# Rwkv mixer: denominators scanned first, a seeded reciprocal, and four products on GpSimd

## The chip, the cores and the metric

The kernel runs on one core of a Trainium2 chip. The metric is the device time of one execution in microseconds (us); several executions are timed and their median is given. A profile is one execution, recorded by the hardware profiler.

## What is computed

A decoder of four blocks; x has 4 sequences of 256 tokens with 128 features. Each block adds to x an attention of its own kind, a cross attention and a feed-forward part, and normalises x after each of the three. The change touches one of these twelve stages, block 2's attention, an RWKV mixer:

```
def _wkv(w, u, k, v):
    wn = -jnp.exp(w)
    def step(carry, kv):
        aa, bb, pp = carry
        kt, vt = kv
        ww = u + kt
        p = jnp.maximum(pp, ww)
        e1 = jnp.exp(pp - p)
        e2 = jnp.exp(ww - p)
        y = (e1 * aa + e2 * vt) / (e1 * bb + e2)
        ww2 = pp + wn
        p2 = jnp.maximum(ww2, kt)
        e1b = jnp.exp(ww2 - p2)
        e2b = jnp.exp(kt - p2)
        return ((e1b * aa + e2b * vt, e1b * bb + e2b, p2), y)
...
xs = jnp.pad(x, ((0, 0), (1, 0), (0, 0)))[:, :-1]
xk = x * time_mix_k + xs * (1.0 - time_mix_k)
...
rwkv = jax.nn.sigmoid(r) * _wkv(w, u, k, v)
return jnp.einsum('btc,dc->btd', rwkv, Wo)
```

k, v and r are products of the mixed x with Wk, Wv and Wr.

## The kernel before

The program is twelve stages, one behind the other, each a block with an instruction list written out by hand for every engine: SyncE (DMA issues), GpSimd, TensorE, ScalarE and VectorE. Engines wait for one another by counters; an engine works its list in order. Between two stages all engines meet. `rwkv_mixer` is stage 7. All its tensors but x_tok have features on the 128 partitions and the 4 x 256 tokens along the free dimension, 1024 elements of float32, and the whole work of a step is one instruction over all of them, except the scans and the end of the stage, which go sequence by sequence (`for b in range(B)`, 256 elements each).

The stage begins with the norm of the stage before (class `Entry`: statistics, `norm_root` on ScalarE, `norm_rstd` and the normalised `x_tok` on VectorE, transposes to `x_feat`). VectorE then mixes neighbours into `xm`; TensorE multiplies `xm` with three matrices, into PSUM, for k, v and r. VectorE copies k, ScalarE copies v, and `er` = exp(-r) is taken straight from PSUM. The running maximum `pp` is a scan along time on VectorE; e1b, e2b, e1 and e2 are differences on VectorE that ScalarE turns into exponentials in place. Numerators `aa` and denominators `bb` are scans (L1988, L1990). Then y is formed: `num` = e1 aa + e2 v (L1994, L1996, L1998) and `den` = (e1 bb + e2)(1 + er) (L1995, L1999, L2002), since sigmoid(r) = 1 / (1 + exp(-r)). Sequence by sequence VectorE takes the reciprocal of `den` (L2005) and multiplies (L2007); TensorE waits for each of these (`gated`) and multiplies with Wo (L1930), and VectorE adds the halves to x_tok (L2012). GpSimd fills three columns at the start and does nothing else.

The stage behind, a cross attention, opens with the same norm on VectorE (L146 to L164), four memsets on GpSimd, and on TensorE and ScalarE the projection of keys with its casts (L967, L973, L1156), behind which ScalarE takes the root.

Of the kernel before, what the change touches and what calls it, by code (L numbers as in the profile page):

```python
# [1869 lines left out]
def rwkv_mixer(core, w):  # L1870
# [5 lines left out]


    nc, ps, x_tok, x_feat = core.nc, core.ps, core.x_tok, core.x_feat
    names = "own own_act k_ready v_ready r_ready mixed taken y_ready expo gated filled".split()
    sig = {n: core.counter("rw_" + n) for n in names}  # L1880
    loaded = core.counter("rw_loaded")
    with ExitStack() as ctx:
        def sb(name, shape, dt=FP32):
            return core.tensor(ctx, "rw_" + name, shape, dt)

        mats = sb("mats", [P, 4, P])
        cols = sb("cols", [P, 5])
# [7 lines left out]
        er = sb("er", [P, B, S])  # L1895
        num, den = sb("num", [P, B, S]), sb("den", [P, B, S])

        def banks(n):
            return ps[:, n:n + 2, :].rearrange("p n (b s) -> p (n b) s", s=S)

        entry = yield [(mats[:, :, :], w["mats"], loaded), (cols[:, :], w["cols"], loaded)]
        with nc.Block(no_gpsimd_drain=True) as block:
            @block.sync
            def _(sp):
                entry.on_sync(sp)

            @block.gpsimd
            def _(pool):
# [26 lines left out]
            @block.scalar  # L1935
            def _(act):
                entry.on_scalar(act)
                act.wait_ge(*loaded(32))
                act.activation(wn[:, :], cols[:, 3:4], ACT.Exp).then_inc(sig["own_act"].sem, 1)
                act.wait_ge(*sig["own_act"](1))  # L1940
                act.mul(wn[:, :], wn[:, :], -1.0).then_inc(sig["own_act"].sem, 1)
                act.wait_ge(*sig["v_ready"](1))
                act.copy(v[:, :, :], banks(2)).then_inc(sig["taken"].sem, 1)
                act.wait_ge(*sig["r_ready"](1))
                act.activation(er[:, :, :], banks(4), ACT.Exp, scale=-1.0).then_inc(sig["taken"].sem, 1)
                for n, e in enumerate((e1b, e2b, e1, e2)):
                    act.wait_ge(*sig["expo"](n + 1))
                    act.activation(e[:, :, :], e[:, :, :], ACT.Exp).then_inc(sig["own_act"].sem, 1)

            @block.vector  # L1950
            def _(dve):
# [3 lines left out]
                own = Steps(sig["own"])  # L1955
# [9 lines left out]
                own.done(dve.tensor_copy(k[:, :, :], banks(0)))  # L1965
                dve.wait_ge(*own.last())
                dve.wait_ge(*sig["filled"](3))
                dve.wait_ge(*sig["own_act"](2))
# [5 lines left out]
                old, new = pp[:, :, 0:S], pp[:, :, 1:S + 1]  # L1974
                dve.scalar_tensor_tensor(e1b[:, :, :], old, wn[:, 0:1], new, ALU.add, ALU.subtract)\
                   .then_inc(sig["expo"].sem, 1)
                dve.tensor_tensor(e2b[:, :, :], k[:, :, :], new, ALU.subtract).then_inc(sig["expo"].sem, 1)
                own.done(dve.tensor_tensor(top[:, :, :], old, uk[:, :, :], ALU.max))
                dve.wait_ge(*own.last())
                dve.tensor_tensor(e1[:, :, :], old, top[:, :, :], ALU.subtract).then_inc(sig["expo"].sem, 1)  # L1980
                dve.tensor_tensor(e2[:, :, :], uk[:, :, :], top[:, :, :], ALU.subtract).then_inc(sig["expo"].sem, 1)
                dve.wait_ge(*sig["taken"](1))
                dve.wait_ge(*sig["own_act"](4))
                dve.wait_ge(*sig["expo"](4))
                own.done(dve.tensor_tensor(top[:, :, :], e2b[:, :, :], v[:, :, :], ALU.mult))
                dve.wait_ge(*own.last())
# [5 lines left out]
                dve.wait_ge(*sig["own_act"](6))  # L1992
# [982 lines left out]
```

## Time and profile before

| what | us |
|---|---|
| median of 3 runs | 1395.37 (1394.93 to 1399.35) |
| the profiled execution, its own time | 1394.05 |
| its span, first to last instruction | 1391.9 |
| TensorE busy | 1182.3 |
| VectorE busy | 908.3 |
| ScalarE busy | 523.1 |
| GpSimd busy | 225.6 |
| this stage's VectorE work from the copy of k (810.83) to the end of the second addition to x (845.26) | 34.43, of which VectorE is busy 33.02 |

The span begins with the first and ends with the last instruction; 2.15 us of the profiled execution's time lie outside it. Busy shares are means over twelve stages with different limits, so they don't say what limits this one.

### The profile page before, as it was taken

To read this page: it belongs to the slowest core of one execution; us is meant where nothing else is said; L and a number is where in the kernel's file an instruction comes from. 1 tells how busy PE (TensorE), PEld (TensorE's weight loads), DVE (VectorE), ACT (ScalarE), POOL (GpSimd) and SP (SyncE) were. 2 spreads that over 40 slices of the span, in tenths; PEclk is the share of its full clock that TensorE was granted. 3 is DMA by queue.
4 is the path that set the end of the run, shared out by engine and by line. 5 is a ranking of instruction groups with operands and counts; after the bars stand their busy time and mean duration, and the time that the engine had idled before them with its cause. 6 is when DMAs were issued, how large, how long until landed. Compare 5 with 4: busy or idle time off the path is not lost. (4 is left out here: it accounts for less than half of the span.)

```text
span 1391.9 us, 21043 instructions
## 1 busy us (share of the span) xinstructions
PE 1182.3 (85%) x8007; PEld 671.0 (48%) x8026; DVE 908.3 (65%) x1695; ACT 523.1 (38%) x845; POOL 225.6 (16%) x147
## 2 busy tenths in 40 slices
PE   5799998956767668899899936999999699999997
PEld 4345665322223225333677614446666345667664
DVE  3776667679999996554522297765457746776445
ACT  1464322552333333344333322553227544443221
POOL 0100000118888881000000001000000120000000
PEclk8799999887888888999999967899999999999999
DMA  2711111203444542600111005301110100000110
GB/s 60 158 26 32 31 37 54 81 19 121 151 165 140 174 141 76 114 2 1 40 46 31 24 0 109 74 1 41 40 52 1 45 21 2 2 2 25 29 40 27
DMA packets 62054, 77.74 MB, mean 56 GB/s; under 512 B 6705, under 2 KB 50361, under 8 KB 61954
## 3 DMA queue, kind: packets, MB, share of 16 engines
q1 hardware_dynamic: 61954, 76.40, 19.6%
q8 instruction: 64, 1.05, 0.3%
q14 instruction: 36, 0.29, 0.1%
HBM read 66.16 MB, written 10.22 MB: 55 GB/s over the span
## 5 line engine op out<-in xcount | busy, mean ns | idle before, releaser
L2506 POOL TENSOR_TENSOR mb_dbu<-mb_du,mb_b_row 128x1024 f32<-128x1024 f32 x64 | 149.3, 2355 | 85.4 <-DVE mb_du L2741 60.3
L2606 PE MATMUL ps<-mb_hc,ident 128*128 128x512 f32 x192 | 111.3, 711 | 59.9 <-DVE mb_hc L2775 59.9
L1253 DVE TENSOR_REDUCE sa_mx<-ps 128x4 f32<-128x1024 f32 x96 | 116.5, 1222 | 68.3 <-PE ps L1050 67.4
L1506 DVE TENSOR_TENSOR ff_hid<-ff_gate,ps 128x512 f32<-128x512 f32 x104 | 71.3, 687 | 114.5 <-PE ps L1455 97.0
L1180 ACT ACTIVATE sa_probs<-ps 128x1024 f32<-128x1024 f32 x96 | 98.3, 1024 | 102.0 <-PE ps L1085 102.0
L1493 ACT ACTIVATE ff_gate<-ps 128x512 f32<-128x512 f32 x104 | 61.9, 597 | 192.4 <-PE ps L1451 192.4
L2696 ACT ACTIVATE ps<-mb_delta,mb_a 128x1020 f32<-128x1020 f32 x64 | 71.1, 1111 | 141.2 <-DVE ps L2768 141.2
L2768 DVE TENSOR_TENSOR_SCAN ps<-ps,mb_dbu 128x1024 f32<-128x1024 f32 x48 | 110.3, 2298 | 6.2
L1467 PEld LDWEIGHTS ps<-ff_ring,ff_hid 128*128 128x128 f32 x832 | 100.6, 192 | 23.4 <-issue 23.4
L1451 PE MATMUL ps<-x_feat,ff_ring 128*128 128x512 f32 x208 | 107.6, 599 | 0.1
L1455 PE MATMUL ps<-x_feat,ff_ring 128*128 128x512 f32 x208 | 107.1, 597 | 0.0
L1467 PE MATMUL ps<-ff_ring,ff_hid 128*128 128x128 f32 x832 | 100.8, 275 | 0.0
L2606 PEld LDWEIGHTS ps<-mb_hc,ident 128*128 128x128 f32 x192 | 38.3, 213 | 121.2 <-DVE mb_hc L2775 84.3
L1393 DVE SCALAR_TENSOR_TENSOR x_tok<-ps,ff_wt,x_tok 128x128 f32<-128x128 f32 x280 | 75.5, 343 | 8.6 <-PE ps L1467 4.0
L1393 DVE SCALAR_TENSOR_TENSOR x_tok<-ps,ne_wt,x_tok 128x128 f32<-128x128 f32 x64 | 17.3, 342 | 87.5 <-PE ps L1619 87.5
L1680 ACT ACTIVATE ne_relu<-ps,ne_b 128x512 f32<-128x512 f32 x64 | 44.0, 688 | 68.3 <-PE ps L1602 68.3
L1619 PEld LDWEIGHTS ps<-ne_ring,ne_relu 128*128 128x128 f32 x512 | 62.0, 192 | 14.8 <-issue 14.8
L1455 PEld LDWEIGHTS ps<-x_feat,ff_ring 128*128 128x128 f32 x208 | 39.8, 191 | 50.4 <-issue 49.3
L1103 PE MATMUL ps<-sa_probs,sa_blocks 128*32 128x256 f32 x768 | 63.0, 400 | 0.0
L1602 PE MATMUL ps<-ne_normed,ne_ring 128*128 128x512 f32 x128 | 62.0, 609 | 0.4 <-DVE ne_normed L1694 0.4
L1619 PE MATMUL ps<-ne_ring,ne_relu 128*128 128x128 f32 x512 | 62.2, 275 | 0.0
L1103 PE MATMUL ps<-sa_probs,sa_ones 128*32 128x256 f32 x768 | 60.0, 385 | 0.0
(354 smaller groups left out, 1995.6 us busy)
## 6 DMA issues: line engine op xcount, KB each, us to landing
mb_b_row<-L1a_bc SPq DMA_DIRECT2D x32, 512.0 KB, 4.9
mb_c_row<-L1a_bc SPq DMA_DIRECT2D x32, 512.0 KB, 4.0
ne_ring<-in_L1f_mats SPq DMA_DIRECT2D x8, 512.0 KB, 3.5
ff_ring<-in_L0f_units SPq DMA_DIRECT2D x18, 192.0 KB, 2.4
ff_ring<-in_L3f_units SPq DMA_DIRECT2D x18, 192.0 KB, 2.4
ff_ring<-in_L2f_units SPq DMA_DIRECT2D x16, 192.0 KB, 2.4
sa_rows<-L0x_copies SPq DMA_DIRECT2D x12, 192.0 KB, 4.1
sa_rows<-L1x_copies SPq DMA_DIRECT2D x12, 192.0 KB, 4.1
```

The source lines that it names most:

```text
L1103: last = pe.matmul(ps[h * WIDE:(h + 1) * WIDE, PS_MIX, sums * S:(sums + 1) * S], weights, probs[:, u % 2, h // 2, h % 2, t, :], start=g == ...
L1180: act.activation(probs[:, u % 2, p, :, :, :].rearrange("p a t q -> p a (t q)"), ps[:, PS_SC:PS_SC + 2, :], ACT.Exp, scale=SCALE).then_inc( ...
L1253: dve.tensor_reduce(mx[:, u % 2, 2 * p:2 * p + 2, :].rearrange("p a t -> p (a t)"), ps[:, 2 * p:2 * p + 2, :].rearrange("p a (t k) -> p (a ...
L1393: return dve.scalar_tensor_tensor(own, product, self.wt[:, t, e:e + 1], own, ALU.mult, ALU.add)
L1451: pe.matmul(ps[:, GATE + h, :], ring[:, s, 0:P], cols, start=True, stop=True)\
L1455: pe.matmul(ps[:, UP + h, :], ring[:, s, P:2 * P], cols, start=True, stop=True)\
L1467: last = pe.matmul(ps[:, OUT + 2 * (e % 2) + h, t * P:(t + 1) * P], hid[:, n % 2, h, t * P:(t + 1) * P], ring[:, n % SLOTS, 2 * P:3 * P], ...
L1506: dve.tensor_tensor(hid[:, n % 2, h, :], gate[:, n % 2, h, :], ps[:, UP + h, :], ALU.mult)\
L1619: last = pe.matmul(ps[:, out_bank(i, h), t * P:(t + 1) * P], relu[:, n % 2, h, t * P:(t + 1) * P], ring[:, e % 2, 1, u, :], start=u == t = ...
L2506: pool.tensor_tensor(dbu[:, k % INPUTS, :], du[:, n // N, h, :], b_row[:, n % 2, :], ALU.mult)\
L2606: last = pe.matmul(ps[:, 4 + 2 * h + n, :], core.ident[:, :], hc[:, i % 2, n * HALF:(n + 1) * HALF], start=False, stop=k // 2 % N == N - 1)
L2768: dve.tensor_tensor_scan(way(scan(k), r), way(decay(k), r), way(dbu[:, k % INPUTS, :], r), 0.0, ALU.mult, ALU.add).then_inc(sig["scanned"] ...
```

## The change

The denominators are scanned first, and their chain is brought to its end before the numerators' scans begin. sigmoid(r) is written as exp(min(r, 0)) / (1 + exp(-|r|)): `cap` is the upper factor and goes into the numerator, `room` the exponential below and goes into the denominator. The reciprocal instruction goes; instead ScalarE makes `seed` = exp(-ln(den)), and VectorE refines it: num seed (den seed - 2), which is minus the quotient, so that x is got by a subtraction. u + k moves from VectorE to ScalarE. Four products move to GpSimd or are new there: `uv` = e2b v, `vg` = v cap, `e1g` = e1 cap, `vg` = e2 vg; the second and third are new, because the gate is multiplied into the numerator's parts. There are 18 more counters, and the next stage's GpSimd clears them.

```diff
@@ GpSimd
                 pool.memset(bb[:, :, 0:1], 0.0).then_inc(sig["filled"].sem, 1)
+                pool.wait_ge(*sig["v_taken"](1))
+                pool.wait_ge(*sig["e2b_ready"](1))
+                pool.tensor_tensor(uv[:, :, :], e2b[:, :, :], v[:, :, :], ALU.mult).then_inc(sig["in_ready"].sem, 1)
+                pool.wait_ge(*sig["capped"](2))
+                pool.tensor_tensor(vg[:, :, :], v[:, :, :], cap[:, :, :], ALU.mult).then_inc(sig["in_gated"].sem, 1)
+                pool.wait_ge(*sig["tops_ready"](1))
+                pool.tensor_tensor(e1g[:, :, :], e1[:, :, :], cap[:, :, :], ALU.mult).then_inc(sig["own_gated"].sem, 1)
+                pool.wait_ge(*sig["tops_ready"](2))
+                pool.wait_ge(*sig["in_gated"](1))
+                pool.tensor_tensor(vg[:, :, :], e2[:, :, :], vg[:, :, :], ALU.mult).then_inc(sig["fresh_gated"].sem, 1)
@@ ScalarE
+                act.wait_ge(*sig["k_taken"](1))
+                act.activation(uk[:, :, :], k[:, :, :], ACT.Identity, bias=cols[:, 4:5]).then_inc(sig["uk_taken"].sem, 1)
...
-                act.activation(er[:, :, :], banks(4), ACT.Exp, scale=-1.0).then_inc(sig["taken"].sem, 1)
-                for n, e in enumerate((e1b, e2b, e1, e2)):
-                    act.wait_ge(*sig["expo"](n + 1))
-                    act.activation(e[:, :, :], e[:, :, :], ACT.Exp).then_inc(sig["own_act"].sem, 1)
+                act.activation(room[:, :, :], banks(4), ACT.Abs).then_inc(sig["r_taken"].sem, 1)
+                act.activation(cap[:, :, :], banks(4), ACT.Relu, scale=-1.0).then_inc(sig["capped"].sem, 1)
...
+                act.wait_ge(*sig["capped"](1))
+                act.activation(cap[:, :, :], cap[:, :, :], ACT.Exp, scale=-1.0).then_inc(sig["capped"].sem, 1)
+                for n, e in enumerate((e1, e2)):
+                    act.wait_ge(*sig["tops_made"](n + 1))
+                    act.activation(e[:, :, :], e[:, :, :], ACT.Exp).then_inc(sig["tops_ready"].sem, 1)
+                act.wait_ge(*sig["r_taken"](1))
+                act.activation(room[:, :, :], room[:, :, :], ACT.Exp, scale=-1.0).then_inc(sig["rooms_ready"].sem, 1)
+                act.wait_ge(*sig["den_made"](1))
+                act.activation(seed[:, :, :], den[:, :, :], ACT.Ln).then_inc(sig["log_ready"].sem, 1)
+                act.wait_ge(*sig["log_ready"](1))
+                act.activation(seed[:, :, :], seed[:, :, :], ACT.Exp, scale=-1.0).then_inc(sig["seed_ready"].sem, 1)
@@ VectorE
-                own.done(dve.tensor_scalar(uk[:, :, :], k[:, :, :], cols[:, 4:5], None, ALU.add))
...
-                own.done(dve.tensor_tensor(top[:, :, :], e2b[:, :, :], v[:, :, :], ALU.mult))
-                dve.wait_ge(*own.last())
                 for b in range(B):
-                    own.done(dve.tensor_tensor_scan(aa[:, b, 1:S + 1], e1b[:, b, :], top[:, b, :], 0.0,
-                                                    ALU.mult, ALU.add))
                     own.done(dve.tensor_tensor_scan(bb[:, b, 1:S + 1], e1b[:, b, :], e2b[:, b, :], 0.0,
                                                     ALU.mult, ALU.add))
...
-                own.done(dve.tensor_tensor(num[:, :, :], e1[:, :, :], aa[:, :, 0:S], ALU.mult))
                 own.done(dve.tensor_tensor(den[:, :, :], e1[:, :, :], bb[:, :, 0:S], ALU.mult))
-                own.done(dve.tensor_tensor(v[:, :, :], e2[:, :, :], v[:, :, :], ALU.mult))
                 dve.wait_ge(*own.last())
-                own.done(dve.tensor_tensor(num[:, :, :], num[:, :, :], v[:, :, :], ALU.add))
                 own.done(dve.tensor_tensor(den[:, :, :], den[:, :, :], e2[:, :, :], ALU.add))
...
-                own.done(dve.scalar_tensor_tensor(den[:, :, :], er[:, :, :], 1.0, den[:, :, :], ALU.add, ALU.mult))
+                dve.scalar_tensor_tensor(den[:, :, :], room[:, :, :], 1.0, den[:, :, :], ALU.add, ALU.mult)\
+                   .then_inc(sig["den_made"].sem, 1)
+                dve.wait_ge(*sig["in_ready"](1))
+                for b in range(B):
+                    own.done(dve.tensor_tensor_scan(aa[:, b, 1:S + 1], e1b[:, b, :], uv[:, b, :], 0.0,
+                                                    ALU.mult, ALU.add))
...
+                dve.wait_ge(*sig["own_gated"](1))
+                own.done(dve.tensor_tensor(num[:, :, :], e1g[:, :, :], aa[:, :, 0:S], ALU.mult))
+                dve.wait_ge(*own.last())
+                dve.wait_ge(*sig["fresh_gated"](1))
+                own.done(dve.tensor_tensor(num[:, :, :], num[:, :, :], vg[:, :, :], ALU.add))
...
+                dve.wait_ge(*sig["seed_ready"](1))
                 for b in range(B):
-                    own.done(dve.reciprocal(den[:, b, :], den[:, b, :]))
+                    own.done(dve.tensor_tensor(den[:, b, :], den[:, b, :], seed[:, b, :], ALU.mult))
+                    own.done(dve.tensor_tensor(num[:, b, :], num[:, b, :], seed[:, b, :], ALU.mult))
                     dve.wait_ge(*own.last())
-                    dve.tensor_tensor(num[:, b, :], num[:, b, :], den[:, b, :], ALU.mult)\
+                    dve.scalar_tensor_tensor(num[:, b, :], den[:, b, :], 2.0, num[:, b, :], ALU.subtract, ALU.mult)\
                        .then_inc(sig["gated"].sem, 1)
```

Three places show how the lists differ. In the rows below e1 and e2 both read as `rw_e_1`, and a scan reads as SCALAR_TENSOR_TENSOR with 256 elements. VectorE, from the e2 subtraction to the reciprocals, before:

```order
L1981 TENSOR_TENSOR rw_e_1<-rw_uk,rw_top 128x1024
L1985 TENSOR_TENSOR rw_top<-rw_e2b,rw_v 128x1024
L1988 SCALAR_TENSOR_TENSOR rw_aa<-rw_e1b,rw_top 128x256
L1990 SCALAR_TENSOR_TENSOR rw_bb<-rw_e1b,rw_e2b 128x256
L1994 TENSOR_TENSOR rw_num<-rw_e_1,rw_aa 128x1024
L1995 TENSOR_TENSOR rw_den<-rw_e_1,rw_bb 128x1024
L1996 TENSOR_TENSOR rw_v<-rw_e_1,rw_v 128x1024
L1998 TENSOR_TENSOR rw_num<-rw_num,rw_v 128x1024
L1999 TENSOR_TENSOR rw_den<-rw_den,rw_e_1 128x1024
L2002 SCALAR_TENSOR_TENSOR rw_den<-rw_er,rw_den 128x1024
L2005 RECIPROCAL rw_den<-rw_den 128x256
L2007 TENSOR_TENSOR rw_num<-rw_num,rw_den 128x256
```

The two scans stand there four times in turn, and so do the last two rows. The same place on VectorE after the change:

```order
L2009 TENSOR_TENSOR rw_e_1<-rw_uk,rw_top 128x1024
L2013 SCALAR_TENSOR_TENSOR rw_bb<-rw_e1b,rw_e2b 128x256 x4
L2017 TENSOR_TENSOR rw_den<-rw_e_1,rw_bb 128x1024
L2019 TENSOR_TENSOR rw_den<-rw_den,rw_e_1 128x1024
L2022 SCALAR_TENSOR_TENSOR rw_den<-rw_room,rw_den 128x1024
L2026 SCALAR_TENSOR_TENSOR rw_aa<-rw_e1b,rw_uv 128x256 x4
L2030 TENSOR_TENSOR rw_num<-rw_e1g,rw_aa 128x1024
L2033 TENSOR_TENSOR rw_num<-rw_num,rw_vg 128x1024
L2038 TENSOR_TENSOR rw_den<-rw_den,rw_seed 128x256
L2039 TENSOR_TENSOR rw_num<-rw_num,rw_seed 128x256
L2041 SCALAR_TENSOR_TENSOR rw_num<-rw_den,rw_num 128x256
```

Two products of 1024 elements are gone from the list, all three steps of the denominator stand ahead of the numerators' scans, and a reciprocal and a product became three short instructions. ScalarE in this stage, before:

```order
L1939 ACT_TABLE_LOAD
L1939 ACTIVATE rw_wn<-rw_cols 128x1
L1941 ACTIVATE rw_wn<-rw_wn 128x1
L1943 COPY rw_v<-ps 128x1024
L1945 ACTIVATE rw_er<-ps 128x1024
L1948 ACTIVATE rw_e1b<-rw_e1b 128x1024
L1948 ACTIVATE rw_e2b<-rw_e2b 128x1024
L1948 ACTIVATE rw_e_1<-rw_e_1 128x1024 x2
```

And after, from the exponential of e1b on:

```order
L1963 ACTIVATE rw_e1b<-rw_e1b 128x1024
L1965 ACTIVATE rw_e2b<-rw_e2b 128x1024
L1967 ACTIVATE rw_cap<-rw_cap 128x1024
L1970 ACTIVATE rw_e_1<-rw_e_1 128x1024 x2
L1972 ACTIVATE rw_room<-rw_room 128x1024
L1974 ACT_TABLE_LOAD
L1974 ACTIVATE rw_seed<-rw_den 128x1024
L1976 ACT_TABLE_LOAD
L1976 ACTIVATE rw_seed<-rw_seed 128x1024
```

Two more exponentials, a logarithm and two table loads came in, one ahead of the logarithm and one ahead of the exponential behind it; ahead of this piece u + k is new, and r is read twice. GpSimd after the change, where the list before ends with the three memsets:

```order
L1913 MEMSET rw_pp 128x4
L1914 MEMSET rw_aa 128x4
L1915 MEMSET rw_bb 128x4
L1918 TENSOR_TENSOR rw_uv<-rw_e2b,rw_v 128x1024
L1920 TENSOR_TENSOR rw_vg<-rw_v,rw_cap 128x1024
L1922 TENSOR_TENSOR rw_e1g<-rw_e_1,rw_cap 128x1024
L1925 TENSOR_TENSOR rw_vg<-rw_e_1,rw_vg 128x1024
L1905 UNCONDITIONAL_BRANCH
```

Four products with both inputs and the output in SBUF now stand in GpSimd's list.

## Rows read from the trace of the kernel before

**Rows 1.** Timeline, VectorE in the stage: start us, us, then [idle <-releaser].

```profile
810.83 1.23 DVE L1965 COPY rw_k<-ps 128x1024 f32<-128x1024 f32 x1
...
814.45 0.73 DVE L1972 TENSOR_SCALAR rw_uk<-rw_k,rw_cols 128x1024 f32<-128x1024 f32 x1
...
818.80 1.23 DVE L1980 TENSOR_TENSOR rw_e<-rw_pp,rw_top 128x1024 f32<-128x1024 f32 x1
819.94 1.22 DVE L1981 TENSOR_TENSOR rw_e<-rw_uk,rw_top 128x1024 f32<-128x1024 f32 x1
821.29 1.22 DVE L1985 TENSOR_TENSOR rw_top<-rw_e2b,rw_v 128x1024 f32<-128x1024 f32 x1
822.55 0.69 DVE L1988 TENSOR_TENSOR_SCAN rw_aa<-rw_e1b,rw_top 128x256 f32<-128x256 f32 x1
...
827.42 1.23 DVE L1994 TENSOR_TENSOR rw_num<-rw_e,rw_aa 128x1024 f32<-128x1024 f32 x1
...
834.68 1.75 DVE L2005 RECIPROCAL rw_den<-rw_den 128x256 f32<-128x256 f32 x1
836.47 0.42 DVE L2007 TENSOR_TENSOR rw_num<-rw_num,rw_den 128x256 f32<-128x256 f32 x1
836.81 1.74 DVE L2005 RECIPROCAL rw_den<-rw_den 128x256 f32<-128x256 f32 x1
```

**Rows 2.** Timeline, TensorE: the second of four output products.

```profile
839.07 1.22 PE L1930 MATMUL ps<-rw_mats,rw_num 128*128 128x128 f32 x4 [0.90 <-DVE rw_num L2007]
```

**Rows 3.** Timeline, ScalarE: this stage's copy of v; table load and logarithm of stage 4.

```profile
813.22 1.01 ACT L1943 COPY rw_v<-ps 128x1024 f32<-128x1024 f32 x1 [6.81 <-PE ps L1922]
...
269.48 1.28 ACT L2660 ACT_TABLE_LOAD   x1
270.77 2.00 ACT L2660 ACTIVATE mb_du<-mb_hc 128x1024 f32<-128x1024 f32 x2
```

**Rows 4.** Timeline of stage 4: GpSimd products beside VectorE on PSUM and SBUF.

```profile
335.30 4.67 POOL L2506 TENSOR_TENSOR mb_dbu<-mb_du,mb_b_row 128x1024 f32<-128x1024 f32 x2
...
337.47 1.22 DVE L2775 TENSOR_TENSOR mb_hc<-ps,mb_c_row 128x1024 f32<-128x1024 f32 x1
```

**Rows 5.** Line L164: duration ns min/median/max, first and last start; then timeline.

```profile
L164 DVE SCALAR_TENSOR_TENSOR norm_rstd<-norm_root,norm_rstd x12: 166/166/498, 44.0 to 1386.8; 128x8 f32<-128x8 f32 x12
...
1110.90 2.29 POOL L457 CAST xa_k<-xa_kT 128x512 bf16<-128x512 f32 x4 [1.34 <-ACT xa_kT L643]
1111.04 0.50 DVE L164 SCALAR_TENSOR_TENSOR norm_rstd<-norm_root,norm_rstd 128x8 f32<-128x8 f32 x1
```

**Rows 6.** Timeline: the eight normalisations (L168) in stage 4 and in stage 8.

```profile
244.62 4.44 DVE L168 TENSOR_SCALAR x_tok<-x_tok,norm_mv,norm_rstd 128x128 f32<-128x128 f32 x8
246.24 2.35 POOL L2481 TENSOR_TENSOR mb_conv_w<-mb_taps,mb_in_w 128x1024 f32<-128x1024 f32 x1 [2.53 <-DMA mb_fus<-in_L1a_fus]
...
853.09 2.14 DVE L168 TENSOR_SCALAR x_tok<-x_tok,norm_mv,norm_rstd 128x128 f32<-128x128 f32 x8
```

**Rows 7.** Windows: stretch, its us, busy us (count) by engine, PEclk, DMA share, GB/s.

```profile
542.00:543.00 1.00, 1.00 (x4) 0.61 (x4) 1.00 (x8) 0.27 (x1) 1.00 (x1) 1.00 0.02 7
...
848.00:849.00 1.00, 1.00 (x5) 0.68 (x4) 1.00 (x1) 0.23 (x1) 1.00 (x1) 0.50 0.62 197
849.00:850.00 1.00, 1.00 (x8) 0.99 (x8) 0.97 (x1) 0.14 (x1) 1.00 (x2) 0.72 0.00 0
```

**Rows 8.** Timeline, VectorE: the openings of stage 5 and of stage 8.

```profile
541.96 0.87 DVE L146 BATCH_NORM_STATS2 norm_stats<-x_tok 128x6 f32<-128x128 f32 x4 [0.39 <-PEq L2442]
...
546.76 0.20 DVE L158 RECIPROCAL norm_rstd<-norm_root 128x8 f32<-128x8 f32 x1
...
845.62 1.64 DVE L146 BATCH_NORM_STATS2 norm_stats<-x_tok 128x6 f32<-128x128 f32 x8 [0.37 <-PEq L1902]
...
852.25 0.20 DVE L158 RECIPROCAL norm_rstd<-norm_root 128x8 f32<-128x8 f32 x1 [2.27 <-ACT norm_root L136]
```

More of the change, by code:

```diff
@@ L1878, in rwkv_mixer @@
     nc, ps, x_tok, x_feat = core.nc, core.ps, core.x_tok, core.x_feat
-    names = "own own_act k_ready v_ready r_ready mixed taken y_ready expo gated filled".split()
+    names = ("own scaled rates_ready k_ready v_ready r_ready mixed k_taken uk_taken v_taken r_taken capped rooms_ready e1b_made e1b_ready "
+             "e2b_made e2b_ready tops_made tops_ready in_ready in_gated own_gated fresh_gated den_made log_ready seed_ready "
+             "y_ready gated filled").split()
     sig = {n: core.counter("rw_" + n) for n in names}
@@ L1894, in rwkv_mixer @@
         e1, e2, e1b, e2b = (sb(n, [P, B, S]) for n in ("e1", "e2", "e1b", "e2b"))
-        er = sb("er", [P, B, S])
-        num, den = sb("num", [P, B, S]), sb("den", [P, B, S])
+        room, cap = sb("room", [P, B, S]), sb("cap", [P, B, S])
+        seed, vg, e1g = (sb(n, [P, B, S]) for n in ("seed", "vg", "e1g"))
+        num, den, uv = (sb(n, [P, B, S]) for n in ("num", "den", "uv"))
         def banks(n):
@@ L1942, in _ @@
+                act.wait_ge(*sig["k_taken"](1))
+                act.activation(uk[:, :, :], k[:, :, :], ACT.Identity, bias=cols[:, 4:5]).then_inc(sig["uk_taken"].sem, 1)
                 act.wait_ge(*sig["v_ready"](1))
-                act.copy(v[:, :, :], banks(2)).then_inc(sig["taken"].sem, 1)
+                act.copy(v[:, :, :], banks(2)).then_inc(sig["v_taken"].sem, 1)
                 act.wait_ge(*sig["r_ready"](1))
-                act.activation(er[:, :, :], banks(4), ACT.Exp, scale=-1.0).then_inc(sig["taken"].sem, 1)
@@ new lines, in _ @@
+                act.wait_ge(*sig["e2b_made"](1))
+                act.activation(e2b[:, :, :], e2b[:, :, :], ACT.Exp).then_inc(sig["e2b_ready"].sem, 1)
+                act.wait_ge(*sig["capped"](1))
[3 more added lines that the diff above has]
+                    act.activation(e[:, :, :], e[:, :, :], ACT.Exp).then_inc(sig["tops_ready"].sem, 1)
@@ L1964, in _ @@
                 dve.wait_ge(*sig["k_ready"](1))
-                own.done(dve.tensor_copy(k[:, :, :], banks(0)))
-                dve.wait_ge(*own.last())
+                dve.tensor_copy(k[:, :, :], banks(0)).then_inc(sig["k_taken"].sem, 1)
+                dve.wait_ge(*sig["k_taken"](1))
                 dve.wait_ge(*sig["filled"](3))
-                dve.wait_ge(*sig["own_act"](2))
+                dve.wait_ge(*sig["rates_ready"](1))
                 for b in range(B):
@@ L1971, in _ @@
                                                     -1e38, ALU.add, ALU.max))
-                own.done(dve.tensor_scalar(uk[:, :, :], k[:, :, :], cols[:, 4:5], None, ALU.add))
                 dve.wait_ge(*own.last())
                 old, new = pp[:, :, 0:S], pp[:, :, 1:S + 1]
+                dve.tensor_tensor(e2b[:, :, :], k[:, :, :], new, ALU.subtract).then_inc(sig["e2b_made"].sem, 1)
                 dve.scalar_tensor_tensor(e1b[:, :, :], old, wn[:, 0:1], new, ALU.add, ALU.subtract)\
-                   .then_inc(sig["expo"].sem, 1)
@@ L1977, in _ @@
-                dve.tensor_tensor(e2b[:, :, :], k[:, :, :], new, ALU.subtract).then_inc(sig["expo"].sem, 1)
+                   .then_inc(sig["e1b_made"].sem, 1)
+                dve.wait_ge(*sig["uk_taken"](1))
                 own.done(dve.tensor_tensor(top[:, :, :], old, uk[:, :, :], ALU.max))
                 dve.wait_ge(*own.last())
-                dve.tensor_tensor(e1[:, :, :], old, top[:, :, :], ALU.subtract).then_inc(sig["expo"].sem, 1)
-                dve.tensor_tensor(e2[:, :, :], uk[:, :, :], top[:, :, :], ALU.subtract).then_inc(sig["expo"].sem, 1)
@@ L1982, in _ @@
-                dve.wait_ge(*sig["taken"](1))
-                dve.wait_ge(*sig["own_act"](4))
-                dve.wait_ge(*sig["expo"](4))
-                own.done(dve.tensor_tensor(top[:, :, :], e2b[:, :, :], v[:, :, :], ALU.mult))
-                dve.wait_ge(*own.last())
+                dve.tensor_tensor(e1[:, :, :], old, top[:, :, :], ALU.subtract).then_inc(sig["tops_made"].sem, 1)
+                dve.tensor_tensor(e2[:, :, :], uk[:, :, :], top[:, :, :], ALU.subtract).then_inc(sig["tops_made"].sem, 1)
@@ L2004, in _ @@
+                own.done(dve.tensor_tensor(num[:, :, :], num[:, :, :], vg[:, :, :], ALU.add))
+                dve.wait_ge(*own.last())
+                dve.wait_ge(*sig["den_made"](1))
+                dve.wait_ge(*sig["seed_ready"](1))
                 for b in range(B):
-                    own.done(dve.reciprocal(den[:, b, :], den[:, b, :]))
+                    own.done(dve.tensor_tensor(den[:, b, :], den[:, b, :], seed[:, b, :], ALU.mult))
+                    own.done(dve.tensor_tensor(num[:, b, :], num[:, b, :], seed[:, b, :], ALU.mult))
```

16 lines of the change are left out of this document (10 added, 6 removed).

## The prediction

> **What bounds the kernel now.** The change touches one stage of twelve, so I read the views of that stage alone. First the chain of the stage in the order of time on VectorE [rows 1]: from the copy of k at 810.83 us on the engine runs one instruction behind the other, and no row of it names another engine as what ended an idle time. Then TensorE's output products and what ended the idle time before them [rows 2]: 0.90 us of waiting for VectorE's gated result stand before a group of 1.22 us, 2.12 in all. So VectorE alone sets when this stage ends, and any microsecond taken from its row of instructions moves the stage's end. ScalarE stood idle for 6.81 us before it took v [rows 3], and GpSimd has nothing to do here. Third, because the change gives GpSimd reads and writes beside VectorE, I looked for stretches of this trace in which both engines were at work: [rows 4 to 6]. Last, the granted clock around the stage's end [rows 7] and the opening of the stage behind it [rows 8].
>
> **VectorE's own work, without GpSimd's company.** I go by distances between starts, since instructions overlap a little.
> - u + k goes to ScalarE: its 0.73 us, less the 0.08 by which neighbours overlap (1.22 long, 1.14 apart), is a gain of 0.65.
> - The product e2b times v goes to GpSimd: from the start of the e2 subtraction (819.94) to the first scan (822.55) passed 2.61 us; now a scan follows the subtraction directly, as that followed its neighbour, 1.14 us later (818.80 to 819.94). Gain 1.47.
> - From the first scan to the first reciprocal passed 12.13 us (822.55 to 834.68). Eight scans to 827.42 make 0.61 each. Now there are four scans 2.44, two denominator steps that wait for one another 1.26 each (821.29 to 822.55 is such a distance), the gate step 1.14 without a waiter, four scans 2.44, two numerator steps 1.26 each: 11.06. Gain 1.07.
> - Reciprocals: 1.79 to the first product, 2.13 us for each further sequence (834.68 to 836.81), 0.42 at the end: 1.79 + 3 x 2.13 + 0.42 = 8.60. Now each sequence has two products 0.34 apart (836.47 to 836.81), the second ends 0.76 after the first began, the Newton step starts 0.03 later and the next sequence 0.34 behind it: 1.13. Three of these and a last one to its end, 0.79 + 0.42 = 1.21, make 4.60. Gain 4.00.
>
> Sum 7.19, taken as **7.2 us** [rows 1]. The last output product and the two additions to x are as before.
>
> **ScalarE's new work** costs nothing as long as its covers hold [rows 3]. u + k (about 1.0) lies between the copy of k, which ends at 812.06, and v at 813.22. |r| and relu(-r) take one more reading of r, 1.0 us, before the exponents are there. The long piece is the seed: logarithm 1.0, a table load of 1.28 that stands between the two functions, exponential 1.0, with waits 3.4 us. It is covered by four scans and two numerator steps, 2.44 + 2 x 1.26 = 4.96; the other load stands ahead of the wait for the denominator. If that cover were gone, 3.4 us would be on the path; it has 1.5 to spare.
>
> **GpSimd's four products: the term that decides.** A product of this size took GpSimd 2.35 us, here two in 4.67, while VectorE worked on PSUM and one SBUF tensor at its usual 1.22 [rows 4]. That shows neither engine slowed, but in the changed stage every VectorE instruction from the e2 subtraction to the last numerator step has both inputs in SBUF. Of that kind against a reading GpSimd the trace has one instance: a small two-input instruction took 0.50 us where the median of its twelve is 0.166, and it ended, at 1111.54, just behind the first of four GpSimd casts that took 2.29 together from 1110.90, 0.57 each [rows 5]. A second witness is another kind, one input read fast from SBUF: eight that take 2.14 took 4.44, 2.30 more, over a GpSimd product of 2.35 [rows 6]. In both, VectorE stood for the remainder of GpSimd's instruction, not for a share of it.
>
> So I take it that each product costs VectorE nearly its length, 2.25 us, and four cost **9.0 us**. Bounds: nothing below [rows 4], as GpSimd can't speed VectorE up; above, 3.5 each, if a product also has to let one VectorE instruction of 1.22 in between and VectorE waits for both parts, together 14. I choose 2.25 since [rows 5] is the nearest kind and [rows 6] the nearest size. Who goes first doesn't matter to the sum: if VectorE always won, the products would run when it stands at the wait for uv, then for e1g and for vg, and the same 9 us would appear there as idle time, because GpSimd works its four products in order and three VectorE steps wait for them.
>
> The Trainium skill, in "SBUF — State Buffer", section "Who interferes with whom", says that a VectorE instruction with two SBUF inputs contends with a GpSimd instruction that reads SBUF and that the later of the two blocks fully; [rows 5] agrees with 0.50 against 0.166. By that rule the sum below comes to +0.6, by [rows 4] alone to -8.4.
>
> **The clock.** TensorE's granted clock was still at its lower level, 0.50 or 1.2 GHz, at 848 to 849, in the stage behind, and rose to 2.4 GHz during 849 to 850, with TensorE busy throughout. In the opening of stage 5 it was at 2.4 GHz, 1.00 at 542 to 543 [rows 7]. With sequences 1.13 us apart instead of 2.13, groups of 1.22 us leave TensorE no idle time for the last 4.6 us of the stage, so the rise should come nearer to the stage's start. From the first statistics to the reciprocal of the root, the opening took 6.63 us here (845.62 to 852.25) and 4.80 in stage 5, whose list is the same there (541.96 to 546.76), so the gain lies between 0 and 1.83 [rows 8]. I take **1.2**, two thirds, as the rise may still fall a little into the next stage.
>
> **Sum.** -7.2 + 9.0 - 1.2 = +0.6 us on the profiled execution's 1394.05, so 1394.65. The median of the runs shown, 1395.37, is 1.32 above that execution; as a median I forecast **1396 us**, no change that can be measured (0.3%, 4.2 us, is about what this kernel's runs can tell).
>
> **Rivals.**
> - No contention at all (as [rows 4] has it for one SBUF input): -7.2 - 1.2 = -8.4, 1387.0. Against it stands the one row of 0.50. Chance 0.14.
> - Half contention: scans use a second input only every second step and let GpSimd in, so a product costs about 1.1: 4.5 - 8.4 = -3.9, 1391.5, with some 1.5 to either side. No row here shows a scan with two SBUF inputs beside GpSimd. Chance 0.17, half of it beyond 0.3%.
> - Slower: products are broken up, 3.5 us each at the place between the e2 subtraction and the numerator: 14.0 - 8.4 = +5.6, 1401.0. It decides from 3.15 each, (4.2 + 8.4) / 4. For it speaks only that no row has a GpSimd product beside a long VectorE instruction with two SBUF inputs; against it that the products in [rows 4, 6] kept to 2.35. Chance 0.07.
>
> The forecast has 0.62, with a span of its own of 1392.5 to 1399: 2.0 to 2.4 a product and 0 to 1.8 for the clock give -2.2 to +2.4 around the profiled time, and a little for the runs' spread. The range of 1389 to 1400 takes in the half contention but for its fast end, leaves out the case without contention and most of the slower one. Faster by over 0.3%: 0.14 + 0.09 + 0.03 of the forecast's own edge = 0.26; slower: 0.07 + 0.02 = 0.09; within: 0.65.
>
> **What would show it.** VectorE's subtraction e2 and some scans or numerator steps at 2.5 to 3.4 us instead of 1.22 and 0.66, four GpSimd products between about 819 and 832, the seed's exponential done before the last numerator step, Newton sequences 1.13 us apart, and the opening of the next stage nearer to 5 us than to 6.6. If GpSimd's products lie beside VectorE instructions of unchanged length, the 9.0 is wrong and the time falls toward 1387. If the first Newton product waits for ScalarE, the cover of the seed was mis-sized.

## The result and the profile after

| | median us (runs) | kernel before in the same comparison | ratio, 95% interval |
|---|---|---|---|
| changed | 1400.33 (15) | 1395.37 (15) | 1.0028, 1.0017 to 1.0039 |
| changed, second series | 1398.13 (10) | 1397.30 (17) | 1.0014, 0.9999 to 1.0030 |
| changed, third series | 1399.99 (12) | 1397.06 (23) | 1.0026, 1.0010 to 1.0043 |

By the ratios the changed kernel is slower by 0.14% to 0.28%, 1.9 to 3.9 us; the second interval still holds no change, the other two do not. That lies within the 0.3% that the forecast called no change, but 1400.33 is above its 1396 and just outside its range of 1389 to 1400. The profiled execution took 1400.25 us by its own time (span 1398.4) against 1394.05 before.

First VectorE in the changed stage, the timeline (start us, duration us, then the instructions, and in brackets the idle time before them and what ended it), which answers to [rows 1]:

```profile
813.63 1.22 DVE L1993 COPY rw_k<-ps 128x1024 f32<-128x1024 f32 x1
...
820.94 1.23 DVE L2008 TENSOR_TENSOR rw_e<-rw_pp,rw_top 128x1024 f32<-128x1024 f32 x1
822.09 3.37 DVE L2009 TENSOR_TENSOR rw_e<-rw_uk,rw_top 128x1024 f32<-128x1024 f32 x1
825.38 8.78 DVE L2013 TENSOR_TENSOR_SCAN rw_bb<-rw_e1b,rw_e2b 128x256 f32<-128x256 f32 x4
834.19 1.23 DVE L2017 TENSOR_TENSOR rw_den<-rw_e,rw_bb 128x1024 f32<-128x1024 f32 x1
...
837.85 2.43 DVE L2026 TENSOR_TENSOR_SCAN rw_aa<-rw_e1b,rw_uv 128x256 f32<-128x256 f32 x4
...
842.84 0.43 DVE L2038 TENSOR_TENSOR rw_den<-rw_den,rw_seed 128x256 f32<-128x256 f32 x1
...
843.98 0.41 DVE L2038 TENSOR_TENSOR rw_den<-rw_den,rw_seed 128x256 f32<-128x256 f32 x1
...
848.76 0.69 DVE L2046 TENSOR_TENSOR x_tok<-x_tok,ps 128x512 f32<-128x512 f32 x1 [0.72 <-PE ps L1943]
849.82 1.65 DVE L146 BATCH_NORM_STATS2 norm_stats<-x_tok 128x6 f32<-128x128 f32 x8 [0.37 <-PEq L1905]
...
856.90 0.20 DVE L158 RECIPROCAL norm_rstd<-norm_root 128x8 f32<-128x8 f32 x1 [2.74 <-ACT norm_root L136]
```

From the copy of k to the end of the second addition to x the stage takes 35.82 us (813.63 to 849.45), where it took 34.43: +1.39. Two rows are long. The subtraction e2 takes 3.37 where the one ahead of it, of the same size, takes 1.23; and four scans take 8.78 where the same number over aa takes 2.43. That is 2.15 + 6.34 = 8.5 us of VectorE standing still, and neither row has a wait in brackets: the time is inside the instructions. Beside them, GpSimd's timeline:

```profile
821.97 2.41 POOL L1918 TENSOR_TENSOR rw_uv<-rw_e2b,rw_v 128x1024 f32<-128x1024 f32 x1 [20.06 <-ACT rw_e2b L1965]
824.33 3.33 POOL L1920 TENSOR_TENSOR rw_vg<-rw_v,rw_cap 128x1024 f32<-128x1024 f32 x1
827.62 2.72 POOL L1922 TENSOR_TENSOR rw_e1g<-rw_e,rw_cap 128x1024 f32<-128x1024 f32 x1
830.31 2.72 POOL L1925 TENSOR_TENSOR rw_vg<-rw_e,rw_vg 128x1024 f32<-128x1024 f32 x1
```

The first product begins just ahead of e2 (821.97 against 822.09) and ends at 824.38; e2 ends 1.08 us after that, about its own length. These times read as if it stood until the product was over, and ran then. The second product is 3.33 long where one took 2.35 [rows 6], as if it let e2 through first. The last two, 2.72 each, are longer by 0.37, with the scans (0.61 apart) between them. The four scans one by one (ns, min/median/max) fit this:

```profile
L2013 DVE TENSOR_TENSOR_SCAN rw_bb<-rw_e1b,rw_e2b x4: 660/2757/2837, 825.4 to 833.5; 128x256 f32<-128x256 f32 x4
```

Three of them are long, one for each of the three products still to come, and the last, which starts behind the products, takes the usual 0.66. As of 833.03, when the last product ends, VectorE is back to its usual times.

ScalarE's seed, which answers to [rows 3], is covered as it was meant to be:

```profile
837.97 1.06 ACT L1974 ACTIVATE rw_seed<-rw_den 128x1024 f32<-128x1024 f32 x1 [9.18 <-DVE rw_den L2022]
839.04 1.28 ACT L1976 ACT_TABLE_LOAD   x1
840.34 1.06 ACT L1976 ACTIVATE rw_seed<-rw_seed 128x1024 f32<-128x1024 f32 x1
```

It is done at 841.40, and VectorE's last numerator step ends at 842.81.

TensorE's output products now run without a gap (4.61 us from 844.11, [rows 2] before), but the granted clock does not come up for it. The windows (stretch, its length, busy us and count by engine, PEclk, DMA share, GB/s), which answer to [rows 7]:

```profile
844.00:848.00 4.00, 3.89 (x14) 3.29 (x15) 3.90 (x11) 0.00 (x0) 0.00 (x0) 0.50 0.00 0
...
854.00:855.00 1.00, 1.00 (x6) 0.94 (x6) 0.17 (x1) 0.12 (x1) 1.00 (x4) 0.50 0.42 131
855.00:856.00 1.00, 1.00 (x8) 1.00 (x6) 0.00 (x0) 0.98 (x2) 0.34 (x2) 0.60 0.00 0
856.00:857.00 1.00, 0.25 (x3) 0.06 (x1) 0.10 (x1) 0.99 (x3) 0.00 (x0) 1.00 0.25 74
```

It stands at the lower level, 1.2 GHz, until past 855, more than 5 us into the next stage, where before it rose 4 us into it. The opening of stage 8 takes 7.08 us (849.82 to 856.90) where it took 6.63 [rows 8].

**A third place is stage 9, two stages behind the change.** From its first statistics to those of stage 10 it takes 94.65 us, 93.39 before. Its own list is unchanged. TensorE's timeline there, of the kernel before, and the window of its opening:

```profile
941.90 4.37 PE L284 MATMUL ps<-ident 128*128 128x128 bf16 x48 [0.71 <-PEq L907]
946.10 1.04 PE L274 MATMUL ps<-ident,x_tok 128*128 128x128 f32 x8
```

```profile
942.00:945.00 3.00, 3.00 (x30) 3.00 (x29) 2.47 (x18) 1.44 (x2) 0.00 (x0) 0.50 0.48 133
```

And of the changed kernel:

```profile
946.00 2.84 PE L284 MATMUL ps<-ident 128*128 128x128 bf16 x48 [0.71 <-PEq L907]
948.83 2.12 PE L274 MATMUL ps<-ident,x_tok 128*128 128x128 f32 x8
...
955.79 1.91 PE L1451 MATMUL ps<-x_feat,ff_ring 128*128 128x512 f32 x2
957.50 1.37 PE L1455 MATMUL ps<-x_feat,ff_ring 128*128 128x512 f32 x2
958.71 1.02 PE L1451 MATMUL ps<-x_feat,ff_ring 128*128 128x512 f32 x2
```

```profile
946.00:950.00 4.00, 4.00 (x53) 3.36 (x53) 3.48 (x22) 1.58 (x3) 0.00 (x0) 1.00 0.54 148
955.00:958.00 3.00, 3.00 (x5) 1.29 (x4) 1.85 (x7) 2.14 (x3) 0.00 (x0) 0.50 0.00 0
```

Both executions have a dip of the granted clock to 0.50, of about the same length. Before, it fell on the 48 products of the identity that TensorE makes while VectorE normalises. There it cost little: the products behind the transposes (L1333) end 7.98 us into the stage with the dip and 7.64 without. After the change it falls 9 to 12 us into the stage, on products with the weights, which VectorE and ScalarE wait for, and a pair of them takes 1.91 instead of 1.02.

### The profile page after: what moved, and what is told of

It reads as the page before. It is cut to its first block and busy times, and to the rows that moved or that the text cites. A ratio compares the mean times of both kernels' runs of the same rounds, so it can differ in the third digit from the quotient of the medians.

```text
span 1398.4 us, 21098 instructions
## 1 busy us (share of the span) xinstructions
PE 1193.4 (85%) x8026; PEld 673.8 (48%) x8026; DVE 910.1 (65%) x1696; ACT 532.2 (38%) x853; POOL 236.8 (17%) x151
## 5 line engine op out<-in xcount | busy, mean ns | idle before, releaser
L1451 PE MATMUL ps<-x_feat,ff_ring 128*128 128x512 f32 x208 | 109.7, 610 | 0.0
L1455 PE MATMUL ps<-x_feat,ff_ring 128*128 128x512 f32 x208 | 108.9, 606 | 0.0
```

Of the source, the lines that this page charges most:

```text
L1451: pe.matmul(ps[:, GATE + h, :], ring[:, s, 0:P], cols, start=True, stop=True)\
L1455: pe.matmul(ps[:, UP + h, :], ring[:, s, P:2 * P], cols, start=True, stop=True)\
```

## The experiments

In the table each run's profile is put in the same three intervals: from the first statistics (L146) of a stage to those of the next. "Three" is the sum's difference to the first profile of the kernel before, 47.64 + 96.28 + 93.39 = 237.31 us. "Opening" is that of stage 8, as in [rows 8], and "clock up" is when, in us from the start of stage 8, the granted clock rises from 0.50 to 1.00, as in [rows 7].

| kernel | stage 7 | stage 8 | stage 9 | three | opening | clock up | timed against before |
|---|---|---|---|---|---|---|---|
| before, first profile | 47.64 | 96.28 | 93.39 | 0 | 6.63 | 3.9 | |
| before, second profile | 47.67 | 97.07 | 93.37 | +0.80 | 6.97 | 4.7 | |
| changed | 49.04 | 96.18 | 94.65 | +2.56 | 7.08 | 6.0 | 1.0028 |
| changed, second series | 49.05 | 96.37 | 94.65 | +2.76 | 7.09 | 6.0 | 1.0014 |
| changed, third series | 49.05 | 96.35 | 94.65 | +2.74 | 7.09 | 6.0 | 1.0026 |
| products on VectorE | 45.08 | 95.75 | 96.29 | -0.19 | 6.23 | 3.1 | 1.0006 |
| operands in PSUM | 40.66 | 96.33 | 93.44 | -6.88 | 6.69 | 4.1 | 0.9955 |
| two products | 44.78 | 95.88 | 96.31 | -0.34 | 6.38 | 3.4 | |
| reciprocal kept | 53.01 | 97.66 | 93.45 | +6.81 | 7.09 | 5.4 | |
| PSUM, TensorE busy | 40.18 | 94.65 | 93.06 | -9.42 | 4.70 | up throughout | 0.9937 |
| changed, TensorE busy | 48.53 | 95.58 | 96.31 | +3.11 | 6.21 | down at its start, up again at 3.1 | 1.0017 |

The opening goes with this rise: 6.2 to 7.0 us where the rise comes at 3.1 to 4.7, 7.1 where it comes at 5.4 or later, and 4.70 where the clock is up throughout.

My theory was that GpSimd's products stop VectorE in full for as long as both of VectorE's inputs lie in SBUF, and that nothing else in the stage is dear. The rivals: the scans' length comes from the new order or from ScalarE's additional work, or the seed and the Newton step bring less than they seem to.

**The four products on VectorE.** The ten lines of GpSimd's list stand, unchanged but for the engine, ahead of the numerators' scans:

```diff
-                pool.tensor_tensor(uv[:, :, :], e2b[:, :, :], v[:, :, :], ALU.mult)...
...
                 dve.scalar_tensor_tensor(den[:, :, :], room[:, :, :], 1.0, den[:, :, :], ALU.add, ALU.mult)...
+                dve.tensor_tensor(uv[:, :, :], e2b[:, :, :], v[:, :, :], ALU.mult)...
```

> The four products stand on VectorE, between the gate step and the numerators' scans; GpSimd has none. I look at the stretch from VectorE's copy of k to the end of the second addition to x: 34.43 us in the kernel before, 35.82 in the changed one. Theory one (a GpSimd product stops a VectorE instruction with two SBUF inputs, 2.1 us each): the e2 subtraction is back at 1.22, four denominator scans at 2.44, the products add 4 x 1.14 and a wait, 4.7; stretch 35.82 - 8.5 + 4.7 = 32.0, and the whole time about 2.4 us under the kernel before. Rival (the scans are slow since they now start right behind the exponentials, GpSimd has no part in it): the scans stay at 8.8 and the stretch grows by the products, to 40.5.

VectorE's timeline of this kernel:

```profile
822.83 1.22 DVE L1999 TENSOR_TENSOR rw_e<-rw_uk,rw_top 128x1024 f32<-128x1024 f32 x1
823.97 2.43 DVE L2003 TENSOR_TENSOR_SCAN rw_bb<-rw_e1b,rw_e2b 128x256 f32<-128x256 f32 x4
```

Both long rows are short again, and the stretch is 31.86 us (814.37 to 846.23), 3.96 less than in the changed kernel: four products that VectorE makes itself cost it 4 x 1.14 = 4.56, which is less than the 8.5 that it loses while GpSimd makes them. Yet the time does not follow, where 2.4 us under the kernel before were expected: 1396.42 against 1395.02 (10 and 19 runs), ratio 1.0006 (0.9992 to 1.0021). The table says where it went: stage 9 took 96.29 us, 2.90 more than before.

**VectorE's operands in PSUM, products still on GpSimd.** u + k, the exponential of e1b and the denominators go to PSUM banks that are free by then, and e1 is turned into an exponential a second time, into PSUM:

```diff
-                act.activation(e1b[:, :, :], e1b[:, :, :], ACT.Exp)...
+                act.activation(banks(0), e1b[:, :, :], ACT.Exp)...
...
-                dve.tensor_tensor(e2[:, :, :], uk[:, :, :], top[:, :, :], ALU.subtract)...
+                dve.tensor_tensor(e2[:, :, :], banks(6), top[:, :, :], ALU.subtract)...
...
-                    own.done(dve.tensor_tensor_scan(bb[:, b, 1:S + 1], e1b[:, b, :], e2b[:, b, :], 0.0,
+                    own.done(dve.tensor_tensor_scan(bb[:, b, 1:S + 1], banks(0)[:, b, :], e2b[:, b, :], 0.0,
```

> The four products stay on GpSimd. ScalarE puts the exponential of e1b, u + k and a second exponential of e1 into PSUM banks that are free by then, and the denominators stay in PSUM up to the gate step, so that no VectorE instruction between the e2 subtraction and the numerators' scans has two inputs in SBUF. Theory one (two SBUF inputs are what collides): subtraction 1.22, scans 2.44 to 2.5, GpSimd's products at 2.35 each beside them; stretch 35.82 - 8.5 = 27.3, the whole time 7 us under the kernel before. Rival (any reading GpSimd work beside VectorE slows VectorE): stretch 35 to 36. Second rival (PSUM operands are slower for VectorE): no stops, but each of some 14 instructions longer by 0.1 or more, 29 or above.

VectorE's and GpSimd's timelines of this kernel:

```profile
817.16 1.22 DVE L2012 TENSOR_TENSOR rw_e<-ps,rw_top 128x1024 f32<-128x1024 f32 x1
818.29 2.42 DVE L2016 TENSOR_TENSOR_SCAN rw_bb<-ps,rw_e2b 128x256 f32<-128x256 f32 x4
820.89 1.23 DVE L2020 TENSOR_TENSOR ps<-ps,rw_bb 128x1024 f32<-128x1024 f32 x1 [0.17 <-ACT rw_e L1973]
```

```profile
817.04 2.42 POOL L1918 TENSOR_TENSOR rw_uv<-rw_e2b,rw_v 128x1024 f32<-128x1024 f32 x1 [20.07 <-ACT rw_e2b L1965]
819.43 2.35 POOL L1920 TENSOR_TENSOR rw_vg<-rw_v,rw_cap 128x1024 f32<-128x1024 f32 x1
```

The same GpSimd products lie beside the same VectorE steps, and neither engine is longer: 2.42 for the scans instead of 8.78, 2.35 for the second product instead of 3.33. The stretch is 27.44 us (808.70 to 836.14). The order and ScalarE's work are as in the changed kernel, with an exponential more, so these rivals fall. The time is 1387.61 against 1395.02 (10 and 19 runs), ratio 0.9955 (0.9934 to 0.9975). The Trainium skill, in "SBUF — State Buffer", section "Who interferes with whom", says that a VectorE instruction with at most one SBUF input does not contend with GpSimd, as long as it is not in a performance mode that uses two ports; this trace agrees, 2.42 against 8.78.

**Half as many products.** The gate is not split: exp(-r) goes whole into the denominator as before, and e1 cap and v cap are left out, with ScalarE's steps for cap.

```diff
-                pool.tensor_tensor(vg[:, :, :], v[:, :, :], cap[:, :, :], ALU.mult)...
...
-                pool.tensor_tensor(e1g[:, :, :], e1[:, :, :], cap[:, :, :], ALU.mult)...
...
-                pool.tensor_tensor(vg[:, :, :], e2[:, :, :], vg[:, :, :], ALU.mult)...
+                pool.tensor_tensor(vg[:, :, :], e2[:, :, :], v[:, :, :], ALU.mult)...
```

> The gate is not split (exp(-r) goes whole into the denominator as in the kernel before), so GpSimd has two products instead of four: e2b v and e2 v. Theory one with a price for each product: stretch 35.82 - 2 x 2.1 = 31.6. Rival (a fixed price for GpSimd's start beside VectorE, whatever the count): 35 to 36. If the price hangs on which instruction is met: 31 to 33.

```profile
822.13 3.37 DVE L1999 TENSOR_TENSOR rw_e<-rw_uk,rw_top 128x1024 f32<-128x1024 f32 x1
825.43 4.52 DVE L2003 TENSOR_TENSOR_SCAN rw_bb<-rw_e1b,rw_e2b 128x256 f32<-128x256 f32 x4
```

In this timeline of VectorE e2 is as long as with four products (one lies under it), the scans 4.52: one more product, 2.09 above 2.43. The price goes with the number of products. The stretch is 31.57 us; the one run took 1395.8.

**The reciprocal kept.** Seed and Newton step go, the reciprocal instruction stands in their place:

```diff
-                    own.done(dve.tensor_tensor(den[:, b, :], den[:, b, :], seed[:, b, :], ALU.mult))
-                    own.done(dve.tensor_tensor(num[:, b, :], num[:, b, :], seed[:, b, :], ALU.mult))
+                    own.done(dve.reciprocal(den[:, b, :], den[:, b, :]))
```

> The changed kernel with the reciprocal of the kernel before in place of logarithm, exponential and Newton step; the four products stay on GpSimd. By the sum of the prediction the seed is worth 4.0 us: stretch 35.82 + 4.0 = 39.8. Rival (TensorE's output products, without a pause in the changed kernel, already set the end there, so the seed gave less than VectorE's sum): 38 to 39. In the opening of the next stage, 6.63 before and 7.08 changed, a theory that the clock follows TensorE's pauses says 6.6, as the products are 2.1 us apart again.

The stretch is 39.79 us (814.57 to 854.36), 3.97 longer than in the changed kernel; the one run took 1404.62. The opening of stage 8 did not come out as expected:

```profile
854.73 1.64 DVE L146 BATCH_NORM_STATS2 norm_stats<-x_tok 128x6 f32<-128x128 f32 x8 [0.37 <-PEq L1905]
...
861.82 0.20 DVE L158 RECIPROCAL norm_rstd<-norm_root 128x8 f32<-128x8 f32 x1 [2.57 <-ACT norm_root L136]
```

TensorE's output products stand 2.12 us apart again, with 0.90 of waiting between them, yet the opening takes 7.09, not 6.6. With the same pauses it took 6.63 and 6.97 in the kernel before. Without them it took 7.08 and 7.09 in the changed kernel, but 6.23 and 6.38 with the products on VectorE and with two products. So these pauses do not decide when the clock rises.

**Both kernels once more.**

> The kernel before, once more, for a second profile. In its first profile the experts' stage of block 0, long ahead of the change, took 104.27 us from one norm's start to the next (133.04 to 237.31); in the changed kernel and in four kernels made from it 107.02 to 107.03. If that is chance of one execution, the second profile of the kernel before may show 107.0 as well, and the changed kernel's 3.9 us of median against 1.4 in its stretch are then partly spread of that kind; if it goes with the program, 104.3 again. The stretch itself: 34.43, the next stage's opening 6.63, both theories.

> The changed kernel once more, on the same chip as the kernel before. Stretch 35.82 again and the experts' stage of block 0 either 107.0 (goes with the program) or 104.3 (chance). Whole time: 1.4 us above the kernel before if only the stretch counts, 3.9 or more if the part ahead of it belongs to the program too.

> The changed kernel once more, for its median. By the trace alone the changed stage costs +1.39 us and the stage behind it nothing, so the ratio to the kernel before should be 1.0010. If something outside the stage also pays in every execution, the ratio should be 1.0028 again, as in the first comparison. The stretch from the copy of k to the end of the second x addition should again be 35.8 us.

The kernel before: stretch 34.43 us again, one run at 1397.93, and an opening of stage 8 of 6.97 where 6.63 was expected again. The changed kernel: 35.81 and 35.83. These profiles also sort the rest of the difference. Stage 3, the first block's experts, was 104.27 us in the first profile of before and 107.03 in its second, in all three of the changed kernel and, to 0.02, in all the others: 2.76 of the 6.20 us between the first two profiles are chance, not the change. Stage 9 is 93.4 in both profiles of before and 94.65 in all three of the changed kernel: this goes with the change. So does a smaller piece in stage 10, which the table leaves out: 72.56 and 72.53 in the two profiles of before, 74.62, 73.06 and 73.06 in those of the changed kernel, and again with the dips of the granted clock at other places. The three stages of the table come to +2.6 to +2.8 us against the first profile of before, and +1.8 to +2.0 against its second, stage 10 adds at least 0.5; the timed series, 1.9 to 3.9. The second and third series cannot tell the cases of their forecasts apart by themselves: the second holds everything from no change to 4.2 us, and 1.0010 is the edge of the third's interval. The first excludes 1.0010.

**TensorE kept busy ahead of the output products.** To see what the clock is worth, 64 products of the identity run as soon as the denominators are made, into a PSUM bank that is free; first on top of the kernel with operands in PSUM:

```diff
+                pe.wait_ge(*sig["den_made"](1))
+                for _ in range(64):
+                    pe.matmul(ps[:, 2, 0:P], core.ident16[:, :], core.ident16[:, :], start=True, stop=True)
                 for b in range(B):
                     pe.wait_ge(*sig["gated"](b + 1))
```

> The kernel with operands in PSUM, and 64 small matmuls on TensorE between the gate step and the first output product, into a bank that is free by then; nothing waits for them. It tests the clock term: by the prediction a high clock at the stage's end brings the next stage's opening from 6.63 us (6.69 with operands in PSUM alone) to about 4.8. The stretch stays at 27.4. Theory that the opening counts: the next stage, 96.3 us from norm to norm in the kernel before and 96.2 in the changed one, falls to about 94.5, and the whole time is 8.5 to 9 us under the kernel before. Rival (the opening is hidden behind the keys' part of that stage): opening 4.8, stage still 96.2, whole time 6 to 7 us under the kernel before. Second rival (the clock doesn't rise by then): 6.7.

Windows of this kernel, the output products and then the opening of stage 8:

```profile
835.00:839.00 4.00, 2.46 (x15) 1.70 (x14) 3.69 (x10) 0.00 (x0) 0.00 (x0) 1.00 0.00 0
840.00:844.00 4.00, 3.24 (x22) 2.44 (x20) 3.96 (x17) 2.34 (x4) 4.00 (x2) 1.00 0.32 98
```

The clock is at 2.4 GHz in both, the last addition waits 0.21 us for TensorE instead of 0.72, the opening takes 4.70 (839.71 to 844.41), and stage 8 is 1.68 shorter than without the products. The time is 1388.59 against 1397.30 (6 and 17 runs), ratio 0.9937 (0.9917 to 0.9958): it and the one without the additional products, whose interval overlaps with it, beat both kernels.

Then the same three lines in the changed kernel itself:

> The changed kernel, with 64 products of the identity on TensorE as soon as the denominators are made, written to a PSUM bank that is free by then; the rest is the changed kernel's. If the missed term is TensorE's clock alone, the last output products run at the higher level, the stretch shrinks from 35.82 by the shorter wait of the last x addition to about 35.3, and the opening of the next stage, from the statistics to the reciprocal of the root, falls from 7.08 to about 4.7: in all 2 to 2.5 us less than the changed kernel. If the opening stays at 7, the clock is not what lengthens it, or the output products' rising clock was tied to the PSUM placement.

```profile
846.00:850.00 4.00, 2.13 (x12) 1.56 (x12) 3.73 (x9) 0.00 (x0) 0.00 (x0) 1.00 0.00 0
851.00:853.00 2.00, 2.00 (x4) 0.82 (x3) 1.97 (x15) 0.37 (x1) 2.00 (x1) 0.50 0.00 0
```

Part of it came. In its windows the clock is up under the output products, and the stretch falls to 35.31 us as expected. But the clock drops again with the next stage: 0.50 at 851 to 853, just when that stage's products begin, and the opening takes 6.21 instead of the expected 4.7. Stage 9 is 96.31, so the three stages are at +3.11; 1399.44 against 1397.06 (12 and 23 runs), ratio 1.0017 (1.0001 to 1.0034). That is 0.55 us under the changed kernel's 1399.99, not 2 to 2.5. A clock that is brought up in one stage does not have to stay up, and two stages on it can fall elsewhere.

## Why the prediction was partly right

- **VectorE's own work, -7.2.** Right. With the contention taken out (operands in PSUM) the stretch is 34.43 - 27.44 = 6.99 shorter, with a new wait of 0.17 in it: 7.16. The largest term, the reciprocals at 4.00, measured 3.97. Newton sequences lie 1.12 to 1.14 apart, forecast 1.13. Not quite so is that VectorE alone sets the stage's end: in the kernel before, too, its last addition waits for TensorE, as this row of its timeline shows. The sum left that wait as it was; a higher clock shortened it to 0.21.

```profile
844.57 0.69 DVE L2012 TENSOR_TENSOR x_tok<-x_tok,ps 128x512 f32<-128x512 f32 x1 [0.71 <-PE ps L1930]
```

- **ScalarE covered.** Right: the seed is done 1.4 us ahead of its reader; the forecast gave it 1.5 to spare.
- **Four products, +9.0.** Right in mechanism and nearly in size: 8.5 us, 2.12 a product instead of 2.25. The one row of 0.50 us [rows 5] and the normalisations [rows 6] had the price; [rows 4], where one input came from PSUM, was no witness for this kind. The rivals without contention and with half of it fall: stalls of 8.5 and a stretch of 35.82, where they needed about 27 and 32. The slower rival's 3.5 a product falls too: VectorE gets one instruction in between two products, but it does not pay for it.
- **The clock, -1.2.** Wrong. The step that failed is "so the rise should come nearer to the stage's start". TensorE did lose its gaps, in 4.61 us from 844.11 on, but the granted clock rose later into the next stage, 6.0 us instead of 3.9 or 4.7, and the opening did not get shorter by 1.2: it took 7.08, which is 0.45 more than in the first profile of the kernel before and 0.11 more than in the second. What the step had wrong is that output products without gaps bring the rise forward: without gaps it came at 3.1, 3.4, 4.1 or 6.0, with gaps at 3.9, 4.7 or 5.4. What sets it was not found. Stage 8 as a whole took 96.18 to 96.37, against 96.28 and 97.07 in the two profiles of before: from 0.1 more to 0.9 less, which two profiles cannot settle. The price of a low clock was real: with TensorE busy well ahead, in the kernel with operands in PSUM, stage 8 gained 1.68; in the changed kernel the same lines gave it 0.6 to 0.8 (95.58 against 96.18 to 96.37).
- **The sum.** It took every stage but 7 and 8 as unchanged. That failed with stage 9, +1.26 us in each of the three profiles, and with stage 10, +0.5 or more. In stage 9 a dip of the clock moved from filler work to products on the path. Of +2.56 in the first profile, 1.40 come from stage 7, -0.10 from stage 8 (its opening's loss is made up further on) and 1.26 from stage 9, against a forecast of +0.6. That the time still stayed within 0.3% is owed to the width of that bound and not to the sum.
- **The span.** "-2.2 to +2.4" does not follow from its terms: 2.0 a product and 1.8 for the clock give 8.0 - 7.2 - 1.8 = -1.0. The measured 1.9 to 3.9 us lie across its upper end. Nor does the range cut off a fast end of the half contention: 1391.5 with 1.5 to either side lies wholly within 1389 to 1400.

That the dip's place makes stage 9's difference is read from the windows of eleven profiles, with the same list for the stage in all of them; what puts the dip there was not settled. Stage 9 comes in three lengths. Without a dip on the weights' products it takes 93.1 to 93.5; with a dip of some 3 us on them 94.65; and 96.3 in the kernels with the products on VectorE, with two products, and with TensorE busy in the changed one, where the clock is low for twice as long, from 6 to 13 us into the stage. So it is not the stage's own list that sets its length. The difference between the three series, 1.9 to 3.9 us, lies within their intervals and has no further explanation here.

## What to carry to other kernels

A GpSimd product of two SBUF tensors is not free beside VectorE when VectorE's instructions read two SBUF tensors as well: here it cost VectorE 2.12 us each, more than the 1.14 that VectorE needs to make the product itself; move work to GpSimd only beside VectorE instructions with an operand in PSUM, or put one there. A gain in one stage can be given back in a later one, by a clock dip that falls on other work, as it did in stage 9 with the products on VectorE: compare every stage of the two traces, and profile the kernel before twice, so that chance in one stage isn't taken for the change.

## What was not expected of the hardware

- Scans are stopped by GpSimd in full, as an elementwise instruction is: four scans of 2.43 us took 8.78 over three products, and 4.52 over one. They were the case for half contention.
- GpSimd pays as well, 2.72 to 3.33 for a product of 2.35, and by these times the two engines take turns by whole instructions, one of VectorE's between two products.
- The same stage with the same list took 93.4, 94.65 or 96.3 us, each to within 0.1 in its kernels but for one at 93.06, and another 104.27 or 107.03. In both, the length goes with where a dip of TensorE's granted clock falls: in stage 3 at the stage's start in the short profile, and from 6 to 13 us into it in the ten long ones. Such steps are as large as the whole effect of this change.
